# Convolution and attention hybrid: probabilities transposed two pieces ahead, and six PSUM banks shared in turn by five users

## What was changed

The transposes of piece c+1 of the probabilities move one place ahead: the first two pieces are transposed before the inner rounds, and round c transposes piece c+1 (before: c), so the products of a piece come after the transposes of the two pieces behind it. ScalarE copies in the same order, and a third buffer `prob_t` holds the copies. The two banks of the scores, the three shared ones and the convolution's bank become one ring of six, given out in the order of use to samples, scores, rows, the convolution and probabilities; each use waits until the sixth use before it has been read. The statistics buffer `bn_x` now lies in `offs`, which makes room for the third copy buffer, and the set-up's uses of the scores' banks take other banks of the ring (left out below).

```diff
...
 PLANE = HP * BLOCK
 RING = 5
+BANKS = 6
 PIECES = 3
 ROW_GROUP = 4
...
 
 
+def inner_rounds(step):
+
+    return range(1, max(chunks_in(step - LAG_V), chunks_in(step - LAG_S) - 2, 2))
+
+
 def ring_order():
 
     order = [("rows", 0, n) for n in range(ROW_GROUPS)]
     for step in range(END):
+        ts, v = step - LAG_S, step - LAG_V
         if step < ALL:
             order += [("smp", step, p) for p in range(PIECES)]
+        order += [("score", ts, c) for c in range(min(chunks_in(ts), 3))]
         order += [("rows", *k) for k in rows_of(step)]
-        order += [("prob", step - LAG_V, c) for c in range(chunks_in(step - LAG_V))]
+        if step < ALL:
+            order.append(("conv", step, 0))
+        order += [("prob", v, c) for c in range(min(chunks_in(v), 2))]
+        for c in inner_rounds(step):
+            order += [("prob", v, c + 1)] if c + 1 < chunks_in(v) else []
+            order += [("score", ts, c + 2)] if c + 2 < chunks_in(ts) else []
     return order
 
...
     b, i = image_of(t)
     return (GPI * b + i // PER) % T1_GROUPS * PER + i % PER
-
-
-def inner_rounds(step):
-
-    return range(1, max(chunks_in(step - LAG_V), chunks_in(step - LAG_S) - 2, 2))
 
 
...
         offs = sb("offs", [P, 2 * OFF_W])
         pos_all = sb("pos", [P, TILES, 18])
-        bn_x = sb("bn_x", [P, OFF_CHUNKS, 6])
+        bn_x = offs[:, 0:OFF_CHUNKS * 6].rearrange("p (a k) -> p a k", k=6)
         mv_x = sb("mv_x", [P, 2])
         gstat = sb("gstat", [P, 4])
...
         total = [sb(f"total{r}", [P, 1]) for r in range(2)]
         inv_total = sb("inv_total", [P, 1])
-        prob_t = [sb(f"prob_t{r}", [P, CHUNK]) for r in range(2)]
+        prob_t = [sb(f"prob_t{r}", [P, CHUNK]) for r in range(3)]
         t2 = [sb(f"t2_{r}", [P, PER, C]) for r in range(2)]
         xf = sb("xf", [P, SLOTS, C])
...
         cells = [t.rearrange("(q j) c -> q j c", j=2) for t in pair_table]
 
-        bank_s = [psum(f"bank_s{r}") for r in range(2)]
-        bank_r = [psum(f"bank_r{r}") for r in range(3)]
-        bank_o, bank_conv, bank_misc = psum("bank_o"), psum("bank_conv"), psum("bank_misc")
-        conv_ps, attn_ps = bank_conv[:, 0:P], bank_o[:, 0:P]
+        bank_r = [psum(f"bank_r{r}") for r in range(BANKS)]
+        bank_o, bank_misc = psum("bank_o"), psum("bank_misc")
+        attn_ps = bank_o[:, 0:P]
 
         weights_in, zeroed, border_in = sem("weights_in"), sem("zeroed"), sem("border_in")
...
 
         def ring_bank(use):
-            return bank_r[RING_AT[use] % 3]
+            return bank_r[RING_AT[use] % BANKS]
 
         def key_chunk(b, k0, w):
...
                 q = CHUNKS_BEFORE[t] + c
                 after(prob_tp, q + 1)
-                act.activation(prob_t[q % 2][:, 0:w], ring_bank(("prob", t, c))[:, 0:w], ACT.Copy)\
+                act.activation(prob_t[q % 3][:, 0:w], ring_bank(("prob", t, c))[:, 0:w], ACT.Copy)\
                    .then_inc(prob_ev, 1)
 
...
                 while pieces and not early:
                     scale_first(step + 1, pieces.pop(0))
+                if chunks_in(v) >= 2:
+                    keep_prob(v, 1)
                 for c in inner_rounds(step):
-                    if c < chunks_in(v):
-                        keep_prob(v, c)
+                    if c + 1 < chunks_in(v):
+                        keep_prob(v, c + 1)
                     if c == 1:
                         for use in misc_at(step, "M"):
...
                 after(scored, q + 1)
                 m = mask[:, CHUNK + P - w:] if c == chunks_in(t) - 1 else mask[:, 0:w]
-                dve.tensor_tensor_reduce(prob_at(t, k0, w), bank_s[q % 2][:, 0:w], m, 1.0, NEG, ALU.add, ALU.max,
+                dve.tensor_tensor_reduce(prob_at(t, k0, w), ring_bank(("score", t, c))[:, 0:w], m, 1.0, NEG, ALU.add, ALU.max,
                                          cmax[t % 2][:, c:c + 1]).then_inc(score_ev, 1)
 
...
 
             after(weights_in, 16 * 16)
+            after(zeroed, 6)
             image_stats(0, range(OFF_CHUNKS))
             keep_misc(("gstat", 0, 0))
...
                     after(conv_done, step + 1)
                     after(xt_in[k % T1_GROUPS], 16 * (k // T1_GROUPS + 1))
-                    dve.tensor_tensor(row, conv_ps, row, ALU.add).then_inc(t1_done, 1)
+                    dve.tensor_tensor(row, ring_bank(("conv", step, 0))[:, 0:P], row, ALU.add).then_inc(t1_done, 1)
                     after(t1_done, step + 1)
                     link(dve.bn_stats(bn_a[:], row))
...
             def free_ring(use):
                 k = RING_AT[use]
-                if k >= 3:
-                    what, t, n = RING_ORDER[k - 3]
+                if k >= BANKS:
+                    what, t, n = RING_ORDER[k - BANKS]
                     if what == "smp":
                         after(smp_ev, PIECES * t + n + 1)
                     elif what == "rows":
                         after(rows_ev, ROW_GROUPS * t + n + 1)
+                    elif what == "score":
+                        after(score_ev, CHUNKS_BEFORE[t] + n + 1)
+                    elif what == "conv":
+                        after(t1_done, t + 1)
                     else:
                         after(prob_ev, CHUNKS_BEFORE[t] + n + 1)
...
                     after(smp_ev, PIECES * step + p + 1)
                     if p == 0:
-                        after(t1_done, step)
+                        free_ring(("conv", step, 0))
                     for n in range(3 * p, 3 * p + 3):
-                        last = pe.matmul(conv_ps, smp_t[p][:, n % 3 * P:(n % 3 + 1) * P], convw_t[:, n, :],
+                        last = pe.matmul(ring_bank(("conv", step, 0))[:, 0:P], smp_t[p][:, n % 3 * P:(n % 3 + 1) * P], convw_t[:, n, :],
                                          start=(n == 0), stop=(n == TAPS - 1))
                     if p == PIECES - 1:
...
                     tb, ti = image_of(ts)
                     k0, w = chunks_of(ti)[c]
-                    q = CHUNKS_BEFORE[ts] + c
                     emptied(after, ("query", tb, ti // PER))
-                    after(score_ev, q - 1)
+                    free_ring(("score", ts, c))
                     k, at = GPI * tb + ti // PER, ti % PER * P
-                    pe.matmul(bank_s[q % 2][:, 0:w], qt[k % 2][:, at:at + P], key_chunk(tb, k0, w),
+                    pe.matmul(ring_bank(("score", ts, c))[:, 0:w], qt[k % 2][:, at:at + P], key_chunk(tb, k0, w),
                               start=True, stop=True).then_inc(scored, 1)
 
...
                     for n in range(w // P):
                         at = k0 // P + n
-                        last = pe.matmul(attn_ps, prob_t[q % 2][:, n * P:(n + 1) * P], vals[:, slot(tb, at), :],
+                        last = pe.matmul(attn_ps, prob_t[q % 3][:, n * P:(n + 1) * P], vals[:, slot(tb, at), :],
                                          start=(at == 0), stop=(at == ti))
                     if c == chunks_in(v) - 1:
...
                 if step < ALL:
                     products(2)
+                if chunks_in(v) >= 2:
+                    turn_prob(1)
                 rounds = inner_rounds(step)
                 for c in rounds:
-                    if c < chunks_in(v):
-                        turn_prob(c)
+                    if c + 1 < chunks_in(v):
+                        turn_prob(c + 1)
                     if c - 1 < chunks_in(v):
                         attend(c - 1)
...
```

More of the change, by code:

```diff
@@ L581, in _ @@
             after(setup_mm, 1)
-            act.activation(offw_t[:, :, 0:18], bank_s[0][:, 0:TAPS * 18].rearrange("p (t k) -> p t k", k=18),
+            act.activation(offw_t[:, :, 0:18], bank_r[3][:, 0:TAPS * 18].rearrange("p (t k) -> p t k", k=18),
                            ACT.Copy).then_inc(setup_ev, 1)
@@ L587, in _ @@
             after(setup_mm, 2 + TAPS)
-            act.activation(wv_t[:], bank_s[1][:, 0:P], ACT.Copy).then_inc(setup_ev, 1)
-            act.activation(gate_t[:], bank_s[1][:, P:P + E], ACT.Copy).then_inc(setup_ev, 1)
-            act.activation(wqk[:], bank_s[1][:, 2 * P:3 * P], ACT.Copy, scale=SCALE).then_inc(setup_ev, 1)
+            act.activation(wv_t[:], bank_r[4][:, 0:P], ACT.Copy).then_inc(setup_ev, 1)
+            act.activation(gate_t[:], bank_r[4][:, P:P + E], ACT.Copy).then_inc(setup_ev, 1)
+            act.activation(wqk[:], bank_r[4][:, 2 * P:3 * P], ACT.Copy, scale=SCALE).then_inc(setup_ev, 1)
             normalise(0)
@@ L967, in _ @@
             for n in range(TAPS):
-                last = pe.transpose(bank_s[0][:, n * 18:(n + 1) * 18],
+                last = pe.transpose(bank_r[3][:, n * 18:(n + 1) * 18],
                                     raw_off.rearrange("o (c t) -> o c t", t=TAPS)[:, :, n], ident[0:18, 0:18])
@@ L974, in _ @@
                   .then_inc(setup_mm, 1)
-            pe.transpose(bank_s[1][:, 0:P], vals[:, 2, :], ident[:])
-            pe.transpose(bank_s[1][:, P:P + E], vals[0:E, 3, :], ident[0:E, 0:E])
```

(4 more changed lines are left out.)

## The program it belongs to

```python
def _L0_conv_ref(x, offset_w, offset_b, conv_w):
    offset = _conv2d(x, offset_w, STRIDE, K // 2) + offset_b[None, :, None, None]
    ...
    x_off = g_lt[:, None] * gather(qlt_y, qlt_x) + g_rb[:, None] * gather(qrb_y, qrb_x) + g_lb[:, None] * gather(qlt_y, qrb_x) + g_rt[:, None] * gather(qrb_y, qlt_x)
    ...
    return _conv2d(x_off, conv_w, K, 0)

def _L1_attn_ref(x, Wq, Wk, Wv):
    ...
    scores = jnp.einsum('bth,bsh->bts', q, k) * Cd ** (-0.5)
    causal = jnp.tril(jnp.ones((Td, Td), dtype=bool))
    scores = jnp.where(causal, scores, -jnp.inf)
    attn = jax.nn.softmax(scores, axis=-1)
    out = jnp.einsum('bts,bsh->bth', attn, v)
    return out

def _L1_ffn_ref(x, gate_w, gate_b, weight1, weight2):
    # 64 experts, each takes the 8 tokens with the highest gate probability over the image,
    # pools them, runs two linear layers with a gelu between, and adds back to those tokens
    ...

x = x + _L0_conv_ref(_gn(x), ...)
t = _to_tokens(x)
t = t + _L1_attn_ref(_ln_t(t), ...)
t = t + _L1_ffn_ref(_ln_t(t), ...)
x = _from_tokens(t, x)
```

## Baseline

| | before |
|---|---|
| median of 3 runs | 3111.86 us |
| profiled execution | 3109.18 us, span 3107.3 us |
| granted TensorE clock, mean | 0.963 |
| TensorE busy (PE) | 2741.2 us, 88% |
| TensorE weight loads (PEld) | 2106.4 us, 68% |
| VectorE busy (DVE) | 1897.9 us, 61% |
| ScalarE busy (ACT) | 1783.6 us, 57% |
| GpSimd busy (POOL) | 1760.7 us, 57% |
| PE busy from 150 to 2820 us | 2489.95 of 2670.00 us |
| PE busy from 1400 to 1430 us | 30.00 of 30.00 us |
| PE busy from 1610 to 1640 us | 26.23 of 30.00 us |

### One profiled run, no edit

One profiled execution on the slowest core, in us unless ns is written; L12 is line 12 of the kernel. 1 busy time (PEld: TensorE's weight loads), 2 busy tenths in 40 slices (PEclk: granted clock), 3 DMA queues, 4 the chain that ended last, 5 costly groups with the idle time before them and its releaser, 6 DMA issues. The chain is left out here.

```text
span 3107.3 us, 52804 instructions
## 1 busy us (share of the span) xinstructions
PE 2741.2 (88%) x18970; PEld 2106.4 (68%) x18970; DVE 1897.9 (61%) x7110; ACT 1783.6 (57%) x4052; POOL 1760.7 (57%) x1813
## 2 busy tenths in 40 slices
PE   4378999999999999999999999999999998999565
PEld 2356777777767777777777777777777776777343
DVE  1446665876667665866577665766587557664324
ACT  1255666666666666666666666566666666654220
POOL 1677774776467755776477655775477657700000
PEclk9699999999999999999999999999999999999787
DMA  5455333543245323643254324632354324420497
GB/s 110 112 145 146 116 111 89 151 136 95 75 142 146 111 81 105 157 118 99 80 154 135 100 78 123 158 111 87 88 150 143 95 86 111 118 97 8 134 347 284
DMA packets 221408, 383.21 MB, mean 123 GB/s; under 512 B 44553, under 2 KB 131529, under 8 KB 220635
## 3 DMA queue, kind: packets, MB, share of 16 engines
q0 software_dynamic: 86400, 236.04, 26.9%
q1 hardware_dynamic: 130875, 130.41, 14.0%
q10 hardware_dynamic: 3872, 13.37, 1.1%
HBM read 317.04 MB, written 62.65 MB: 122 GB/s over the span
## 5 line engine op out<-in xcount | busy, mean ns | idle before, releaser
L501 POOL DMA_INDIRECT shared<-pair_table,idx x1800 | 1749.0, 972 | 967.7 <-issue 526.1
L1040 PE MATMUL bank_o<-vals,prob_t 128*128 128x128 f32 x5200 | 696.7, 279 | 74.8 <-ACT prob_t L542 72.7
L748 DVE CUSTOM_DVE_ANT_0 prob<-bank_s,mask 128x512 f32<-128x512 f32 (+3 forms) x728 | 454.4, 631 | 425.0 <-PE bank_s L1018 422.3
L542 ACT ACTIVATE prob_t<-bank_r 128x512 f32<-128x512 f32 (+3 forms) x728 | 395.0, 547 | 555.1 <-PE bank_r L1027 553.0
L1040 PEld LDWEIGHTS bank_o<-vals,prob_t 128*128 128x128 f32 x5200 | 632.6, 192 | 109.1 <-ACT prob_t L542 100.7
L1018 PE MATMUL bank_s<-keys,qt 128*128 128x512 f32 (+3 forms) x1456 | 660.8, 559 | 18.3 <-DVE cmax L748 18.3
L523 ACT ACTIVATE shared<-shared,wa 128x128 f32<-128x128 f32 x1800 | 564.3, 390 | 77.0 <-DMA shared<-pair_table,idx 77.0
L738 DVE SCALAR_TENSOR_TENSOR shared<-shared,wb 128x128 f32<-128x128 f32 x1800 | 511.2, 347 | 115.1 <-ACT shared L523 113.8
L1006 PEld LDWEIGHTS bank_conv<-convw_t,smp_t 128*128 128x128 f32 x3600 | 450.3, 197 | 72.8 <-issue 39.4
L1006 PE MATMUL bank_conv<-convw_t,smp_t 128*128 128x128 f32 x3600 | 484.3, 281 | 16.3 <-ACT smp_t L528 16.3
L1027 PE MATMUL bank_r<-ident,prob 128*128 128x128 f32 x2600 | 405.1, 274 | 1.8 <-ACT prob L607 1.8
(11 more groups left out here) (148 smaller groups left out, 2188.0 us busy)
## 6 DMA issues: line engine op xcount, KB each, us to landing
shared<-in_dram SPq DMA_DIRECT2D x32, 1024.0 KB, 8.7
shared<-pair_table,idx POOLq DMA_INDIRECT x1800
pair_table<-rows_out SPq DMA_DIRECT2D x112, 256.0 KB, 3.5
shared<-in_dram SPq DMA_DIRECT2D x8, 1568.0 KB
t<-in_dram SPq DMA_DIRECT2D x48, 256.0 KB, 3.6
t_dram<-t SPq DMA_DIRECT2D x48, 256.0 KB, 2.4
stage<-t_dram SPq DMA_DIRECT2D x8, 832.0 KB, 7.6
pm_dram<-logit SPq DMA_DIRECT2D x8, 800.0 KB, 10.2
```

The source lines that it names most:

```text
L501: pool.indirect_dma_start(g[t % RING][:, n, :], None, pair_table[b % 2], bass.IndirectOffsetOnAxis(ap=idx[:, b % 2, i * TAPS + n:i * TAPS ...
L542: act.activation(prob_t[q % 2][:, 0:w], ring_bank(("prob", t, c))[:, 0:w], ACT.Copy)\
L748: dve.tensor_tensor_reduce(prob_at(t, k0, w), bank_s[q % 2][:, 0:w], m, 1.0, NEG, ALU.add, ALU.max, cmax[t % 2][:, c:c + 1]).then_inc(scor ...
L1040: last = pe.matmul(attn_ps, prob_t[q % 2][:, n * P:(n + 1) * P], vals[:, slot(tb, at), :], start=(at == 0), stop=(at == ti))
```

## Forecast, written ahead of the run

TensorE was taken to bound the pipeline, so only its own waits could be won. The terms 3112 - 40 - 3 + 8 gave 3077 us, stated as 3080, range 3060 to 3104.

## Timing with the edit

The kernel now needs 1.7% less time.

With the change the kernel takes 3056.55 us (median of 8 runs, 3054.23 to 3064.04), against 3110.31 us for the kernel before (8 runs). The ratio is 0.9833, with a 95% interval of 0.9819 to 0.9846.

A forecast was written before the change was run, and what follows sets the result against it.

The forecast's parts named there:

- the look-ahead's term: In tiles of four pieces, transposing probabilities further ahead removes at most 3 us of attention's products' wait for ScalarE's copies.
- the cost of later samples: In tiles of four or more pieces, one more ScalarE copy before each scaling group delays next samples, costing 8 us.
- The step that named the scores' wait: Third score in a row waits for one of two banks, 136 times; six banks win 18 + 22 = 40 us.
- attention's wait for the copies: In tiles of two or three pieces, products wait for ScalarE's probability copies; nearly all of 72.7 us stays.
- the strongest way to the other side: Scaling delays next samples 0.60 us in 104 tiles of four or more pieces: 62 us, about 3133 us; slower: 0.09.
- The likeliest case: Whole kernel takes 3080 us; faster by over 0.2% was given a chance of 0.80.
- the shading from 3077 to 3080: Forecast total raised from 3077 to 3080 us, as part of one step's gain may return as waits for samples.

## Afterwards

### Why the prediction was right about the direction and wrong about the size

**The main cause.** The gain comes from the scores. A step with three or more pieces of scores issues three in a row; with two banks for them the third had to wait until VectorE had read the first. The six shared banks take that wait away. With the banks alone the kernel took 3063.04 us against 3111.16 for the kernel before, 48.1 us less of the 53.8 us measured for the whole change; with the old wait put back into the changed kernel it took 3104.57 us, 48.0 us more. By the ratios, which compare means, the two are 47 and 45 us. Both edits meet in about the same number, and only the scores' wait on a bank is common to them.

**The step that failed.** The forecast was 3080 us and the time 3056.55. The mechanism was named rightly, but the sum's terms were mis-sized, each of them on the side of too little gain. The largest single miss is the look-ahead's term: 3 us at most, the open wait alone, where the long tiles gave 12.1 us in the trace and the look-ahead alone measured 8.7. Next come the cost of later samples, put at 8 us and measured at 3.3, and the scores, put at 40 us and measured at 43 to 47. For the look-ahead and the scores it is the hidden part of a wait, inside groups that count as busy, that was left out or priced too low.

**The step that named the scores' wait was right.** The prediction counted 136 such waits, 25 of them open (18.3 us) and 111 partly hidden with 0.20 us each, 40 us in all. The traces gave 43.1 us for the whole change and 46.8 us with the banks alone. In the timeline three pieces of scores took 2.78 us to the next start before and take 2.57 us after. The count was right. The size was a little low, since the 25 open waits have a hidden part as well, which the sum left out: at an estimated 0.20 us each that is 5 us more, and the traces put the hidden part at 24.8 to 28.5 us where the sum had 22.

**That attention's wait for the copies would stay was right.** The prediction said that nearly all of the 72.7 us would stay, because ScalarE scales nine samples between the first and the second copy in tiles of two or three pieces. It measured 71.3 us after, and 71.2 us with the look-ahead alone. With both copies moved ahead of the scaling it fell to 1.6 us, so the place of the copies does make it. But the kernel gained only 9.3 us in the medians and 16.6 us in the profiled span: the scaling then comes late, and TensorE's open wait for the next samples rose by 31.7 us, that for small uses of PSUM by 18.3 us. A wait's length in the list of waits was not its price. By steps, the copies ahead won 20.6 us at tiles of three pieces from the second image on and lost 8.4 us at tiles of two, nearly 5 of these where the granted clock had fallen.

**The term for the look-ahead was too small.** The prediction gave it 3 us at most, for tiles of four pieces, because it took TensorE's list on the long tiles to be without a gap. Alone it measured 8.7 us (ratio 0.9972, 0.9962 to 0.9982). The busy record hid the rest. In a tile of four pieces 22 products and 3 transposes took 3.79 us before and take 2.87 us after, of which only 0.38 us had been an open wait. The weight loads show nearly all of the 0.92 us: they waited 0.62 us (which holds the 0.38) and 0.28 us, the second time inside a group that counts as busy. The hint was on record: over the span the weight loads of attention's products waited 100.7 us for the copies and the matmuls 72.7. Over the tiles of four and more pieces this made 9.1 us hidden and 3.0 open. On the old banks the scores' waits took 10.7 us of that back, and the pipeline in that profiled execution was only 1.2 us shorter; where the rest of the 8.7 us arises isn't shown.

**The cost of later scaling did not come as forecast.** The prediction put 8 us for samples that come later, and named 62 us as the strongest way to the other side (which by its own terms is 3134 us and not 3133). The open wait for samples in the pipeline rose by 3.3 us, from 41.7 to 45.0. ScalarE makes one more copy before each group of scaling, but the transposes for that copy also come one place earlier; that the scaling slips little for this reason is likely but was not tested.

**The sum.** The likeliest case was 3080 us, 23 us above the measured one. The cost that was 3.3 and not 8 us makes 5 of them, the look-ahead 6, the scores 3 (by the trace of the change) to 7 (by the banks alone), the shading from 3077 to 3080 another 3, and the kernel before, whose median was 3110.31 us in the comparison and 3111.86 in the prediction, 1.5. What is left, 2 to 5 us, is within the spread of this kernel's runs, which go from 3054.23 to 3064.04 us.

**The clock moves the time by as much as the look-ahead does.** At one step of each image TensorE waits 2.39 us before the convolution. In the profiled execution of the changed kernel the granted clock fell to the 1.2 GHz level behind that wait in all six images with the step (0.61 to 0.63 over four microseconds), and each of these steps took 24.95 us. Where the clock stayed at 1.00 behind a wait of the same length, the step took 23.31 to 23.37 us, as in five of six images with the banks alone. These longer steps, 7.8 us in all, are more than the 2.0 us by which the profiled span of the changed kernel (3059.6 us) is above that of the banks alone (3057.6). The kernel before had one such fall in its six images (0.59, a step of 25.01 us against 23.36), so they are a likely part of why the profiled pair shows 47.7 us of gain and the medians 53.8.

**What stays open.** How much the look-ahead is worth on top of the six banks isn't settled: 3056.55 us with it and 3063.04 us without, with intervals that overlap (0.9819 to 0.9846 and 0.9828 to 0.9867), and the two profiled spans, 3059.6 and 3057.6 us, stand the other way. The traces speak for a gain: with the step of the clock left out, the pipeline from the second image on was 5.5 us shorter with the look-ahead. The two runs of the changed kernel with a mean granted clock of 0.962 took 3054.23 and 3054.38 us, the one with the banks alone at 0.962 took 3063.12, which is too few to show it. Why the clock fell in six images of one execution and in one of another isn't shown. A third bank for the scores alone, with everything else on its old banks, was not tried, as all eight are taken.

The Trainium skill, Perfetto Trace Analysis, section Matmuls, says that independent matmul groups should rotate through different PSUM banks so that the reading of one overlaps the matmuls of the next. The traces agree and add the number: three groups in a row over two banks lost 0.2 us each time where the reader kept pace, over banks that were free they lost nothing.

### What to carry to other kernels

Count the largest burst that an engine issues into one kind of PSUM buffer, and give it that many banks: pooling the banks of several users in the order of use is a way to do it without more of them. Price a wait with hidden parts by the distance between starts of groups, and not by idle time, which here showed 21 us of the 55 us that the scores and attention's products on long tiles had to give. Before a copy is moved ahead on a second engine, ask what it pushes back: if what it pushes back is needed at once, the wait only changes its name.

### What the runs showed of the hardware that was not expected

- TensorE's busy time held a good part of the stalls. It fell by 33.4 us with the same 18970 matmuls, while the mean clock was slightly lower (0.959 after 0.963). The Trainium skill, Perfetto Trace Analysis, section Identifying the Most-Contended Engine, says that matmul busy time is not a good measure of how close a kernel is to its limit, because the instructions are pipelined. The traces agree that it isn't: steps in stretches with 30.00 of 30.00 us busy still had about 0.2 us each to give. The reason that showed here is another one, stalls inside groups that count as busy; the skill's reason was not tested.
- The open waits repeat from image to image to a hundredth of a microsecond. In tiles of the same index the wait for the copies was 1.68 us in seven images of eight, before and after the change, and 1.57 us at the tile behind it in all eight. A per-step table of such waits tells at once what a change touched.
- The same wait of TensorE was followed by a fall of its clock in some images and not in others. Behind 2.4 us of waiting, the granted clock over four microseconds was 0.57 to 0.64 in six images of six with the whole change, in one of six with the banks alone and in four of six with both copies ahead of the scaling, and 1.00 in the rest; a fall cost 1.6 us each time.
